# Self-attention softmax: an add on DVE, one exponential on ACT for four heads, and the sums on DVE

## The chip, the cores and the metric

The kernel runs on all 8 cores of one Trainium2 chip, four sequences of the batch of 32 on each core, with no exchange between the cores. The metric is the device time in microseconds of the slowest core. The five engines of a core are named as in the profile: PE (matmuls), ACT (activations), DVE (vector), POOL (GpSimd) and SP (queues the DMAs).

## The reference

Two transformer blocks run over x [32, 100, 256] with a condition vector and a context [32, 361, 192]. Each block does: layernorm with modulation, self-attention with 16 heads, residual; layernorm, cross-attention to the 361 context rows, residual; layernorm, MLP of width 1024 with gelu, residual. Block 0 has heads of 16 features, block 1 heads of 64 features with rotary embedding. Attention is, for both kinds,

```
def _attend(q, k, v):
    sim = jnp.einsum('bhid,bhjd->bhij', q, k) * HD ** (-0.5)
    attn = jax.nn.softmax(sim, axis=-1)
    out = jnp.einsum('bhij,bhjd->bhid', attn, v)
```

The softmax takes the maximum of a row, the exponentials of the differences and their sum; here the division is done later, on the products with the values.

## The kernel before

The engines run their own instruction streams and meet by semaphores. The order of work is written out by hand. Attention is cut into 160 groups, numbered n: a self group has four heads (scores 100 x 4*100), a cross group one head (scores 100 x 361). The groups run in the order: 16 self groups of block 0 (0 to 15), 48 cross groups of block 0, 8 self groups of block 1 (64 to 71), 16 cross groups of block 0, 16 cross groups of block 1, 8 self groups of block 1 (104 to 111), and 48 cross groups of block 1. There are 32 self groups.

Step n of an engine's stream is its part of group n, parts of groups a few steps back, and then the dense steps that a table (`TIMETABLE`) puts at n. In step n:

- PE does the scores of group n (`scores`, lines 1326 to 1367), the transposes of the probabilities of group n-3 (`transposes`, line 1379), the dense steps, and the products with the values for group n-4 and its partner (`values`, line 1426).
- DVE does the maxima of group n, negated (`maximum`, line 983), at the end of a part the reciprocal of its sums for group n-1 (`invert`, line 1004), the copy of the transposed probabilities of group n-3 where the table `ACT_COPIES` doesn't give it to ACT (line 991), and its dense steps.
- ACT does the copy of group n-3 where it is ACT's (line 955), the exponentials of group n (`exponentials`, line 945), and its dense steps. A self group takes four exponentials, each with the head's maximum as bias and an accumulator output into `sums`; the profile shows each as an ACTIVATE and an ACTIVATION_READ_ACCUMULATOR.
- POOL does its dense steps: the reciprocal square roots of the norms (line 714), half of the rotary embedding (`rotate`, lines 726 and 727), the spreading of the reciprocals over a head's features (line 742), and others.

There are two banks of scores in PSUM (`SCORE_BANKS`), three slots of probabilities (`PROBS`) and two banks of transposed probabilities. PE's scores of group n wait until the exponentials of group n-2 are done (`prob_ready`, line 1331), the exponentials of group n until PE has transposed group n-3. `maximum`, `exponentials` and `transposes` of a group follow each other by `sc_ready`, `max_ready` and `prob_ready`.

A part is the set of heads whose products are normalised together: all 16 heads of a sequence in block 0 (four self groups), 8 heads in block 1 (two self groups). Its chain is: reciprocal on DVE (line 1004), spreading on POOL (`r1`, `r2`), transposes on PE (`n1`, `n2`, line 1308), a copy on ACT (line 841), the product on DVE (line 1114), in block 0 a bias on ACT (`b1`, `b2`, line 806), the output product on PE (`o1`, `o2`) and the residual on DVE (line 1122).

Dense steps that the text names: `st` and `nm` are statistics and normalisation of a layernorm (DVE, lines 1009 to 1014 and 1091, with POOL's root between), `t` its transposes (PE, line 1252) and modulation (ACT, line 849); `q`, `k` projections of self-attention, in block 1 with the rotation on ACT (line 786), DVE (lines 1056 and 1058) and POOL; `q2`, `qs` and `ck`, `ks` queries and keys of cross-attention, in block 1 split into two parts by casts on ACT (lines 816 and 826) and differences on DVE (lines 1129 and 1139); `cv` values (ACT, line 911). PE's dense steps share three PSUM banks and wait until the step three before has been read.

Of the kernel before, what the change touches and what calls it, by code (L numbers as in the profile page):

```python
# [18 lines left out]
ALU = mybir.AluOpType  # L19
# [36 lines left out]
SELF_HEADS = 4  # L56
# [311 lines left out]
def spread(ap, shape):  # L368

    return ap.rearrange("p (m o) -> p m o", o=1).broadcast_to(shape)  # L370
# [7 lines left out]
def two_blocks(nc, a, out):  # L378
    plan = Schedule()
    NG = len(plan.groups)  # L380
    with ExitStack() as ctx:
# [3 lines left out]
        def sem(name):  # L385
            return ctx.enter_context(nc.semaphore(name))
# [164 lines left out]
        turned_ready, rinv_ready = sem("turned_ready"), sem("rinv_ready")  # L551
        probT_ready = {"A": sem("probT_by_act"), "D": sem("probT_by_dve")}
        part_ready = sem("part_ready")
        dve_step, pool_step = sem("dve_step"), sem("pool_step")
        CLEARED = 5
        LIN, ACTS, DVES, POOLS = (plan.at[e] for e in "LADP")
# [36 lines left out]
        def features_done(engine, kind, L, s, p):  # L593

            if L == 0:
                engine.wait_ge(act_done, ACTS["b" + kind[1], L, s, p])
            else:
                engine.wait_ge(dve_done, DVES["n" + kind[1], L, s, p])

        def turned_shape(n):  # L600

# [2 lines left out]
        with nc.Block() as block:  # L604
# [170 lines left out]
            def _(act):  # L775
# [159 lines left out]
                def exponentials(n):  # L935
                    L, kind, s, g = plan.groups[n]
                    keys = KEYS_OF[kind]

                    act.wait_ge(max_ready, n + 1)
                    if n >= PROBS:  # L940
                        act.wait_ge(turned_ready, n - PROBS + 1)
                    part, p, _ = plan.part_of(n)
                    for k, h in enumerate(group_heads(L, kind, g)):
                        at_head = h - p * PART_HEADS[L]
                        ins = nc.scalar.activation(prob[:, n % PROBS, k * keys:(k + 1) * keys],  # L945
                                                   score[0:N, n % SCORE_BANKS, k * keys:(k + 1) * keys], ACT.Exp,
                                                   bias=negmax[:, n % PROBS, k:k + 1],
                                                   accum_out=sums[:, part % SUM_SLOTS, at_head:at_head + 1])
                    ins.then_inc(prob_ready, 1)
# [18 lines left out]
            def _(dve):  # L968
# [10 lines left out]
                def maximum(n):  # L979
                    L, kind, s, g = plan.groups[n]  # L980
                    heads, keys = HEADS_OF[kind], KEYS_OF[kind]
                    dve.wait_ge(sc_ready, n + 1)
                    nc.vector.tensor_reduce(negmax[:, n % PROBS, 0:heads],  # L983
                                            score[0:N, n % SCORE_BANKS, 0:heads * keys].rearrange("p (h k) -> p h k", h=heads),
                                            AX_X, ALU.max, negate=True).then_inc(max_ready, 1)

                def copy_turned(n):
                    if plan.copied[n][0] == "D":
# [5 lines left out]
                def invert(n):  # L994

                    part, _, last = plan.part_of(n)
                    if not last:
                        return
                    heads = PART_HEADS[plan.groups[n][0]]
                    if part >= SUM_SLOTS:  # L1000

                        dve.wait_ge(pool_done, POOLS[spread_out(part - SUM_SLOTS)])
                    dve.wait_ge(prob_ready, n + 1)
                    nc.vector.reciprocal(rinv[:, part % SUM_SLOTS, 0:heads], sums[:, part % SUM_SLOTS, 0:heads]).then_inc(rinv_ready, 1)  # L1004

                def variance(srcs, stats_, mv_, veps_, eps):
# [178 lines left out]
            def _(pe):  # L1185
# [140 lines left out]
                def scores(n):  # L1326
                    L, kind, s, g = plan.groups[n]
                    keys = KEYS_OF[kind]
                    if n >= SCORE_BANKS:

                        pe.wait_ge(prob_ready, n - SCORE_BANKS + 1)
                    heads = group_heads(L, kind, g)
                    pair = together(L, s)
                    if kind == "cross":
# [185 lines left out]
```

## Time and profile before

| | |
|---|---|
| median of 3 runs | 546.05 us (545.0 to 546.94) |
| the profiled execution, its time | 544.67 us |
| its span, slowest core (core 3) | 542.8 us; the eight cores 540.5 to 542.8 |
| busy PE | 486.5 us, 90% of the span |
| busy DVE | 334.4 us, 62% |
| busy ACT | 342.4 us, 63% |
| busy POOL | 208.3 us, 38% |
| the chain that ended last, by engine | PE 61%, DVE 17%, ACT 10%, issue 6%, POOL 2% |

Busy shares are means over the span. The self groups run from 25 to 76 us (block 0), from 199 to 227 us and from 333 to 364 us (block 1). The profiled execution's time is 1.9 us more than its span: what lies before the first and behind the last recorded instruction.

### The profile page before, as it was taken

To read this page: it belongs to the slowest core of one execution; us is meant where nothing else is said; L and a number is where in the kernel's file an instruction comes from. 1 tells how busy PE (TensorE), PEld (TensorE's weight loads), DVE (VectorE), ACT (ScalarE), POOL (GpSimd) and SP (SyncE) were. 2 spreads that over 40 slices of the span, in tenths; PEclk is the share of its full clock that TensorE was granted. 3 is DMA by queue.
4 is the path that set the end of the run, shared out by engine and by line. 5 is a ranking of instruction groups with operands and counts; after the bars stand their busy time and mean duration, and the time that the engine had idled before them with its cause. 6 is when DMAs were issued, how large, how long until landed. Compare 5 with 4: busy or idle time off the path is not lost.

```text
span 542.8 us, 10491 instructions; the slowest of 8 cores (540.5 to 542.8 us)
## 1 busy us (share of the span) xinstructions
PE 486.5 (90%) x3480; PEld 402.3 (74%) x3480; DVE 334.4 (62%) x810; ACT 342.4 (63%) x1043; POOL 208.3 (38%) x250
## 2 busy tenths in 40 slices
PE   2799989999997988989698989999889887999986
PEld 2787768777886855778587777787778777877865
DVE  2323546365634662376788767378798796988640
ACT  1358675466784445666678774668774769677833
POOL 3001132334441554335545249353437334335200
PEclk9969989699999898999989999999989999999998
DMA  7940000832100002000000050000000000000000
GB/s 208 284 174 2 9 31 22 289 118 68 31 1 2 0 1 99 1 3 22 0 2 2 7 177 2 2 0 2 22 2 0 2 1 0 2 2 16 0 2 16
DMA packets 8020, 22.03 MB, mean 41 GB/s; under 512 B 972, under 2 KB 4284, under 8 KB 6560
## 3 DMA queue, kind: packets, MB, share of 16 engines
q1 hardware_dynamic: 7968, 21.36, 12.6%
q8 instruction: 30, 0.49, 0.4%
q14 instruction: 22, 0.18, 0.1%
HBM read 20.95 MB, written 0.41 MB: 39 GB/s over the span
## 4 chain that ended last, share of the span: by engine, by line
PE 61%; DVE 17%; ACT 10%; issue 6%; POOL 2%; DMA 2%; SPq 1%; ACTq 0%; DVEq 0%; POOLq 0%
PE dense L1188 35%; PE features_out L1426 7%; PE score L1345 7%; PE turned L1379 6%; PE score L1365 4%; DVE arena L983 3%; DVE kc L1139 3%; ACT arena L945 2%; DMA arena<-in_w_qkv 2%; DVE q_split L1129 2%; DVE arena L1056 1%; ACT q_split L816 1%; ACT kc L826 1%; DVE arena L1122 1%; DVE arena L991 1%
## 5 line engine op out<-in xcount | busy, mean ns | idle before, releaser
L1188 PE MATMUL dense<-arena 128*128 128x200 f32 (+9 forms) x944 | 211.9, 374 | 20.0 <-ACT arena L793 8.9
L1188 PEld LDWEIGHTS dense<-arena 128*128 128x128 f32 (+5 forms) x944 | 160.7, 198 | 45.8 <-issue 15.9
L945 ACT ACTIVATE arena<-score,arena 100x361 f32<-100x361 f32 (+1 forms) x256 | 114.7, 458 | 84.6 <-DVE arena L983 81.6
L983 DVE TENSOR_REDUCE arena<-score 100x1 f32<-100x361 f32 (+1 forms) x160 | 85.2, 534 | 78.9 <-PE score L1345 45.4
L726 POOL TENSOR_TENSOR arena<-arena 128x361 f32<-128x361 f32 (+1 forms) x56 | 60.0, 1072 | 107.8 <-DVE arena L1058 105.9
L1345 PE MATMUL score<-kc,q_split 128*100 128x362 f32 x256 | 77.1, 384 | 6.8 <-ACT arena L945 4.6
L1379 PE MATMUL turned<-arena 100*121 100x100 f32 (+2 forms) x512 | 80.0, 270 | 0.0
L1379 PEld LDWEIGHTS turned<-arena 100*121 100x121 f32 (+2 forms) x512 | 72.8, 177 | 3.7
L1426 PE MATMUL features_out<-arena 121*64 121x100 f32 (+5 forms) x1024 | 60.0, 261 | 4.2 <-issue 2.7
L1426 PEld LDWEIGHTS features_out<-arena 121*64 121x64 f32 (+5 forms) x1024 | 43.0, 125 | 25.0 <-issue 20.7
L727 POOL TENSOR_TENSOR arena<-arena 128x361 f32<-128x361 f32 (+1 forms) x56 | 59.5, 1063 | 4.4
L955 ACT COPY arena<-turned 121x300 f32<-121x300 f32 (+1 forms) x87 | 37.2, 427 | 36.4 <-PE turned L1379 36.0
L714 POOL TENSOR_TENSOR arena<-arena 100x1 f32<-100x1 f32 (+1 forms) x28 | 17.0, 607 | 96.9 <-DVE arena L1014 91.6
L945 ACT ACTIVATION_READ_ACCUMULATOR arena<-score,arena 100x1 f32 x256 | 52.5, 205 | 0.0
L1345 PEld LDWEIGHTS score<-kc,q_split 128*100 128x100 f32 x256 | 36.2, 173 | 21.0 <-ACT arena L945 7.9
L1139 DVE TENSOR_TENSOR kc<-arena,kc 64x361 fp32r<-64x361 f32 x64 | 43.9, 687 | 6.2 <-ACT kc L826 4.7
L1056 DVE TENSOR_TENSOR arena<-arena 128x361 f32<-128x361 f32 (+1 forms) x56 | 36.2, 647 | 16.8 <-ACT arena L786 16.3
L1188 PE MATMUL dense<-ctx_split,ck_split 96*128 96x362 f32 x192 | 41.8, 355 | 3.4 <-DVE ctx_split L1106 2.7
L742 POOL COPY arena<-arena 100x512 f32<-100x512 f32 (+1 forms) x24 | 13.8, 576 | 71.8 <-DVE arena L1004 35.0
L1188 PE MATMUL dense<-cv_split,ctx_split 96*121 96x512 f32 (+1 forms) x144 | 38.5, 405 | 1.9 <-ACT arena L786 1.9
L1188 PEld LDWEIGHTS dense<-ctx_split,ck_split 96*128 96x128 f32 x192 | 33.3, 198 | 5.1 <-issue 3.0
L826 ACT CAST kc<-arena 64x361 fp32r<-64x361 f32 x64 | 31.4, 490 | 8.3 <-POOL arena L727 7.9
(69 smaller groups left out, 541.8 us busy)
## 6 DMA issues: line engine op xcount, KB each, us to landing
arena<-in_w_f SPq DMA_DIRECT2D x4, 1024.0 KB, 13.3
arena<-in_ctxT SPq DMA_DIRECT2D x4, 270.8 KB, 9.3
arena<-in_wada SPq DMA_DIRECT2D x1, 1024.0 KB, 15.2
arena<-in_wmod SPq DMA_DIRECT2D x1, 1024.0 KB, 17.2
arena<-in_w_q SPq DMA_DIRECT2D x1, 1024.0 KB, 4.8
arena<-in_w_k SPq DMA_DIRECT2D x1, 1024.0 KB, 7.9
arena<-in_w_v SPq DMA_DIRECT2D x1, 1024.0 KB, 10.5
arena<-in_w_o SPq DMA_DIRECT2D x1, 1024.0 KB, 13.1
```

Source lines behind the costliest of these rows:

```text
L726: then_wait(nc.gpsimd.tensor_tensor(runs, runs, repeat(cos[:, 0:n], shape), ALU.mult))
L727: nc.gpsimd.tensor_tensor(dst, dst, swapped[:, ri % ROPE_SLOTS, 0:reps * n], ALU.add).then_inc(pool_done, 1)
L826: ins = nc.scalar.copy(split_keys(s, c)[own, t, 0:M], kc1_raw[own, key_chunk(s, c) % RAW_SLOTS])
L945: ins = nc.scalar.activation(prob[:, n % PROBS, k * keys:(k + 1) * keys], score[0:N, n % SCORE_BANKS, k * keys:(k + 1) * keys], ACT.Exp, b ...
L955: nc.scalar.copy(probT[0:p, n % PROBS, 0:width], turned[0:p, n % TRANSPOSE_BANKS, 0:width])\
L983: nc.vector.tensor_reduce(negmax[:, n % PROBS, 0:heads], score[0:N, n % SCORE_BANKS, 0:heads * keys].rearrange("p (h k) -> p h k", h=heads ...
L1056: then_wait(nc.vector.tensor_tensor(sw.rearrange("p (r n) -> p r n", n=n), dst.rearrange("p (r n) -> p r n", n=n), repeat(sin[:, 0:n], [P, ...
L1139: ins = nc.vector.tensor_tensor(keys[others, t, 0:M], kc1_raw[own, key_chunk(s, i) % RAW_SLOTS], keys[own, t, 0:M], ALU.subtract)
L1188: mm = nc.tensor.matmul(out_, stationary, moving, start=(n == 0), stop=(n == len(pairs) - 1))
L1345: mm = nc.tensor.matmul(score[0:N, n % SCORE_BANKS, 0:MR], split_query(L, s, r)[:, part, head], key, start=part == 0, stop=part == 1)
L1379: mm = nc.tensor.transpose(turned[0:mn, n % TRANSPOSE_BANKS, t * N:(t + 1) * N], prob[:, n % PROBS, m0:m0 + mn], ident[0:N, 0:N])
L1426: mm = nc.tensor.matmul(acc, vals, probs, start=start, stop=stop)
```

## The change

For self groups alone, the subtraction of the maxima and the sums leave ACT. DVE, after the maxima of a group, adds them (they are negated) to the scores of all four heads in one instruction that reads PSUM and writes the slot of probabilities in SBUF. It first waits for its own maxima and, in ACT's stead, for PE's transposes of the group three before. ACT then does one exponential over 400 elements in place, with neither bias nor accumulator. DVE sums the 400 probabilities by head in one reduction, in `invert` of the next step, before the reciprocal where one is due. PE may reuse a bank of scores as soon as the add has read it. Cross groups keep their instructions; where they take a slot of probabilities or sums from a self group they wait for its sums.

```
+        def wait_score_read(engine, n):
+            if plan.groups[n][1] == "self":
+                engine.wait_ge(shifted_ready, self_groups(n + 1))
+            else:
+                engine.wait_ge(prob_ready, n + 1)
...
@@ exponentials(n), ACT
+                    if kind == "self":
+                        act.wait_ge(shifted_ready, self_groups(n + 1))
+                        nc.scalar.activation(probs_of(n), probs_of(n), ACT.Exp).then_inc(prob_ready, 1)
+                        return
                     act.wait_ge(max_ready, n + 1)
                     if n >= PROBS:
                         act.wait_ge(turned_ready, n - PROBS + 1)
+                        if plan.groups[n - PROBS][1] == "self":
+                            act.wait_ge(sums_ready, self_groups(n - PROBS + 1))
                     part, p, _ = plan.part_of(n)
+                    if part >= SUM_SLOTS and not plan.part_of(n - 1)[0] == part:
+                        act.wait_ge(rinv_ready, part - SUM_SLOTS + 1)
...
@@ maximum(n), DVE, behind the tensor_reduce of line 983
+                    if kind == "self":
+                        if n >= PROBS:
+                            dve.wait_ge(turned_ready, n - PROBS + 1)
+                        dve.wait_ge(max_ready, n + 1)
+                        shape = [N, heads, keys]
+                        nc.vector.tensor_tensor(probs_of(n).rearrange("p (h k) -> p h k", h=heads),
+                                                score[0:N, n % SCORE_BANKS, 0:heads * keys].rearrange("p (h k) -> p h k", h=heads),
+                                                spread(negmax[:, n % PROBS, 0:heads], shape), ALU.add).then_inc(shifted_ready, 1)
...
@@ invert(n), DVE
+                    if plan.groups[n][1] == "self":
+                        dve.wait_ge(prob_ready, n + 1)
+                        nc.vector.tensor_reduce(sums_of(n), probs_of(n).rearrange("p (h k) -> p h k", h=SELF_HEADS), AX_X, ALU.add)\
+                          .then_inc(sums_ready, 1)
                     if not last:
                         return
...
-                    dve.wait_ge(prob_ready, n + 1)
+                    if plan.groups[n][1] == "self":
+                        dve.wait_ge(sums_ready, self_groups(n + 1))
+                    else:
+                        dve.wait_ge(prob_ready, n + 1)
...
@@ scores(n), PE
-                        pe.wait_ge(prob_ready, n - SCORE_BANKS + 1)
+                        wait_score_read(pe, n - SCORE_BANKS)
```

`self_groups(n)` counts the self groups among the first n groups, `sums_of(n)` is the place of a group's four sums in `sums`.

## Rows read from the trace of the kernel before

**Rows 1.** Busy time by engine in stretches A and C: us, PE, PEld, DVE, ACT, POOL.

```profile
33.00:76.00 43.00, 40.81 (x346) 31.43 (x346) 17.97 (x42) 31.89 (x152) 4.56 (x9) 0.95 0.03 9
...
333.00:368.00 35.00, 34.84 (x276) 27.07 (x272) 21.82 (x55) 22.55 (x93) 19.20 (x22) 1.00 0.01 2
```

**Rows 2.** What PE waited for, whole span: us in total, times, longest us.

```profile
PE score L1365 <- POOL arena L727: 4.0, 2, 2.0
...
PE score L1365 <- ACT arena L945: 0.5, 1, 0.5
```

**Rows 3.** Groups of instructions by line and shape, ACT: busy us, mean ns, idle before.

```profile
L945 ACT ACTIVATE arena<-score,arena 100x361 f32<-100x361 f32 x128 | 72.3, 565 | 63.4 <-DVE arena L983 60.5 <-PE turned L1379 1.9
...
L945 ACT ACTIVATE arena<-score,arena 100x100 f32<-100x100 f32 x128 | 42.5, 352 | 21.2 <-DVE arena L983 21.0
...
L955 ACT COPY arena<-turned 100x400 f32<-100x400 f32 x21 | 10.3, 493 | 8.4 <-PE turned L1379 8.4
```

**Rows 4.** Groups of instructions by line and shape, DVE.

```profile
L983 DVE TENSOR_REDUCE arena<-score 100x4 f32<-100x400 f32 x32 | 18.2, 569 | 32.8 <-PE score L1365 32.8
...
L1056 DVE TENSOR_TENSOR arena<-arena 128x400 f32<-128x400 f32 x24 | 18.1, 752 | 11.2 <-ACT arena L786 11.1
...
L1114 DVE TENSOR_TENSOR arena<-features_out,arena 128x400 f32<-128x400 f32 x16 | 9.1, 568 | 9.6 <-PE features_out L1426 7.3 <-ACT arena L841 2.2
```

**Rows 5.** Order of time on ACT from 39 us: start us, us, engine, line, operation.

```profile
39.88 0.35 ACT L945 ACTIVATE arena<-score,arena 100x100 f32<-100x100 f32 x1
...
41.16 0.51 ACT L955 COPY arena<-turned 100x400 f32<-100x400 f32 x1
41.53 0.39 ACT L945 ACTIVATE arena<-score,arena 100x100 f32<-100x100 f32 x1
```

**Rows 6.** Order of time on DVE at the end of stretch A; in brackets idle before.

```profile
66.22 0.25 DVE L1004 RECIPROCAL arena<-arena 100x16 f32<-100x16 f32 x1 [1.44 <-ACT arena L945]
...
67.72 0.18 DVE L1012 BATCH_NORM_AGGREGATE arena<-arena 100x2 f32<-100x6 f32 x1
67.94 0.15 DVE L1014 TENSOR_SCALAR arena<-arena 100x1 f32<-100x1 f32 x1
68.01 0.56 DVE L983 TENSOR_REDUCE arena<-score 100x4 f32<-100x400 f32 x1
68.89 0.50 DVE L1091 TENSOR_SCALAR arena<-arena 100x256 f32<-100x256 f32 x1 [0.32 <-POOL arena L714]
```

**Rows 7.** Order of time at the start of stretch B, all engines.

```profile
199.97 0.57 DVE L983 TENSOR_REDUCE arena<-score 100x4 f32<-100x400 f32 x1 [1.18 <-PE score L1365]
...
202.41 1.20 POOL L726 TENSOR_TENSOR arena<-arena 128x400 f32<-128x400 f32 x1 [3.54 <-DVE arena L1058]
...
207.07 0.92 PE L1365 MATMUL score<-arena 64*100 64x100 f32 x8 [2.04 <-POOL arena L727]
```

**Rows 8.** Order of time at the end of stretch C, all engines.

```profile
355.11 0.57 DVE L983 TENSOR_REDUCE arena<-score 100x4 f32<-100x400 f32 x1 [0.29 <-PE score L1365]
...
357.32 0.42 DVE L1122 TENSOR_TENSOR arena<-dense,arena 100x256 f32<-100x256 f32 x1 [0.42 <-PE dense L1188]
...
362.60 0.57 DVE L1114 TENSOR_TENSOR arena<-features_out,arena 128x400 f32<-128x400 f32 x1 [0.27 <-ACT arena L841]
...
365.31 0.53 DVE L983 TENSOR_REDUCE arena<-score 100x1 f32<-100x361 f32 x1
...
365.87 0.56 ACT L945 ACTIVATE arena<-score,arena 100x361 f32<-100x361 f32 x1
...
367.51 0.53 DVE L983 TENSOR_REDUCE arena<-score 100x1 f32<-100x361 f32 x1 [1.68 <-PE score L1345]
...
367.97 1.25 PE L1188 MATMUL dense<-ctx_split,ck_split 96*128 96x362 f32 x6 [0.16 <-ACT arena L841]
```

**Rows 9.** The chain that ended last, two of its pieces on ACT: start us, us, what.

```profile
68.61 1.34 ACT arena L945 x8
...
360.94 1.17 ACT arena L945 x7
```

More of the change, by code:

```diff
@@ L553, in two_blocks @@
         part_ready = sem("part_ready")
+        shifted_ready, sums_ready = sem("shifted_ready"), sem("sums_ready")
         dve_step, pool_step = sem("dve_step"), sem("pool_step")
@@ L598, in features_done, with self_groups, sums_of @@
                 engine.wait_ge(dve_done, DVES["n" + kind[1], L, s, p])
+        def self_groups(n):
+            return sum(kind == "self" for _, kind, _, _ in plan.groups[:n])
+        def wait_score_read(engine, n):
[3 more added lines that the diff above has]
+                engine.wait_ge(prob_ready, n + 1)
+        def sums_of(n):
+            L, kind, s, g = plan.groups[n]
+            part, p, _ = plan.part_of(n)
+            heads = [h - p * PART_HEADS[L] for h in group_heads(L, kind, g)]
+            return sums[:, part % SUM_SLOTS, heads[0]:heads[-1] + 1:heads[1] - heads[0]]
         def turned_shape(n):
```

## The prediction

> **What bounds the kernel now.** I first read two of the three stretches in which the self-attention groups run [rows 1]: A (groups 0 to 15, block 0, to 76 us) and C (groups 104 to 111, block 1); B (groups 64 to 71, from 199 us) lies between. The reader is to see that PE is busy for 40.8 of 43 us in A and for 34.8 of 35 in C, that ACT has much to do in A (31.9 us) and less in C (22.6), and that DVE looks free, 18.0 of 43 us in A. These shares invite the change. The second view, what PE waited for, takes much of the invitation back [rows 2]: in the whole run PE's score products of the self groups stood still for the exponentials once, for 0.5 us, and for the rotation on POOL twice, 4.0 us together. The third view is the order of time at the places where the chain that ended last leaves PE [rows 6 to 9]. At the end of A it runs through ACT and DVE in turn, at the start of B from DVE over POOL to PE, and at the end of C along DVE with hardly a gap and over ACT back to PE at 367.97. There a microsecond more on DVE is a microsecond more of the whole.
>
> **What each piece costs.** One exponential of 100x100 takes 352 ns [rows 3], with an accumulator read behind it that overlaps the next: from the first of a group at 39.88 to the copy behind all four at 41.16 is 1.28 us [rows 5]. What replaces them is one exponential over 400 elements. Its nearest row is the 100x400 copy, 493 ns, its upper bound the exponential of 361 elements with bias and accumulator, 565 ns [rows 3]. I take 0.50, being nearer to the copy (no bias operand, no accumulator), and the copy's distance to the next instruction, 0.37 us (41.16 to 41.53) [rows 5]. ACT so gives back 0.91 us a group, 29 us over the 32 groups.
>
> DVE gets two instructions a group. The add reads scores in PSUM and maxima in SBUF and writes 400 elements: the normalisation of line 1114 has such operands and this width, 568 ns [rows 4]. The sum reads 400 elements in SBUF: the maximum of this shape takes 569 ns from PSUM. I take 0.57 for both. An instruction that needs nothing of the one before starts about 0.08 before that ends (67.94 plus 0.15, the maximum at 68.01), one that waits for it about 0.04 after (67.72 plus 0.18, next at 67.94) [rows 6]. So the add, which waits for its maximum, moves what is behind it by 0.61, the sum by 0.49: 1.10 us a group, 35 us in all; the reciprocal at the end of a part now waits for the sum too, 0.1 more. The upper bound of either is the rotation's product of two SBUF operands, 752 ns on average [rows 4], 0.18 more for each instruction. The lower bound on the time is nothing, where DVE was idle anyhow.
>
> On the spread between 568 and 752 the Trainium skill has a rule, on its page SBUF — State Buffer, section Who interferes with whom: a VectorE instruction with two SBUF inputs contends with a reading GpSimd, one with at most one SBUF input does not, and a tensor_reduce never does on this chip. By it a group costs 1.10, by the row of line 1056 it would be 1.46; the row of line 1114, one operand in PSUM, agrees with the rule. Against the change speaks the page VectorE: DVE Perf Modes, section Rules for kernel authors, which calls tensor_reduce the slowest VectorE operation and advises restructuring; by the rows the reduction, 569 ns, is no dearer than the product, 568.
>
> Two waits get shorter. PE may overwrite a score bank once the add is done, 0.61 us after the maximum, where it was 0.04 + 1.28 + about 0.1. And the probabilities are ready 0.04 + 0.57 + 0.04 + 0.50 = 1.15 us after the maximum, 0.3 sooner. I cost the first at what PE lost by it, 0.5 us at most [rows 2]. The add also waits for the transposes of three groups before; that costs nothing, as PE issues them right behind the scores that the maximum needs, and they run while DVE takes it. Behind the waiting add stand that step's sum, copy and dense steps on DVE.
>
> **Stage by stage**, with program order kept on each engine.
>
> A. PE works without a pause up to about 52 us, and the longer DVE steps lie beside it. The place that counts is the last layernorm of the first pair. Behind the output product of sequence 1, DVE does a reciprocal (66.22), a copy, the residual, statistics, maximum 13 (68.01) and then the normalisation nm/0/1/1 (68.89), for which PE's transposes and then ACT's modulation t wait [rows 6]. Add 12 and sum 11 fall for the most part into the 1.44 us in which DVE waited for exponentials before 66.22; 0.2 is left. Behind maximum 13 come add 13 and sum 12, 1.10. Less the 0.32 that nm waited for POOL, it starts about 1.0 later. ACT's t is queued behind exponentials 13 and 14; as these get shorter it starts some 0.6 later, and PE's query product with it. I take +0.55.
>
> B. After the scores of group 64 DVE takes the maximum at 199.97, then a reciprocal, a copy and two rotations. POOL starts on the first at 202.41, having waited 3.54 us for DVE, and releases PE's scores at 207.07, which had waited 2.04 us [rows 7]. The add of group 64 stands between maximum and rotations, so all this moves by 0.61. The later adds and sums of B lie beside PE, which from there has work up to 233 us. +0.6.
>
> C. From maximum 110 at 355.11, DVE is idle for 0.42 us before 357.32 and 0.27 before 362.60, and then no more until maximum 113 (365.31) is done [rows 8]. Added up to there: add 110 and sum 109 (1.10), add 111 and sum 110 (1.10), sum 111 (0.49), 0.1 for a reciprocal: 2.8, less 0.7 of idle time, so maximum 113 comes some 2.0 later. The 1.68 us idle behind it (before 367.51) would swallow most of this for DVE. But ACT's exponential 113 (365.87) needs that maximum, and behind it on ACT stand a key cast, the copy of line 841 that frees the bank for PE's product at 367.97, a value copy and the query casts that DVE needs next. All of them move by 2.0. I take +2.0.
>
> Sum: 0.55 + 0.6 + 2.0 = 3.15 us. The profiled execution took 544.67 (542.8 of span and 1.9 around it), so 547.8; the median of the three runs, 546.05, lies 1.4 above it, so I predict 549.0 for a median.
>
> **Rivals.**
> *ACT's relief wins (faster).* The chain carries exponentials of self groups in four pieces at the end of A and one in C, such as 1.34 us at 68.61 and 1.17 at 360.94 [rows 9]. At 0.50 each, with the adds hidden, that gives back 0.8 a piece, 4.0 in all, less B's 0.6: 542.6. For it speaks that DVE stood idle for 25 us of A and has to take in 16 times 1.10 there. It decides when a group's add is done before ACT comes free from the group ahead. Against it: DVE's order puts each add and sum ahead of the residuals and norms that the chain awaits. 0.15.
> *C's delay is swallowed (no change).* If ACT's exponential 113 isn't what holds the chain, only what outlasts the 1.68 us remains, 0.4; with A at 0 and B at 0.6 that is +1.0: 547.0. 0.21.
> *Contention (slower still).* If add and sum pay the 0.18 of line 1056 each, a group costs 1.46, a third more: 0.9 + 0.8 + 3.0, so 550.8. 0.10, low because of line 1114.
> *My forecast*: 0.54, with a range of its own from 547.7 to 550.8.
>
> **Range and chances.** A measurement of this kernel tells about 0.3% (1.6 us) from no change, so slower begins at 547.7. My forecast and contention are slower, but for a thin edge: 0.62. The swallowed delay and that edge are the same: 0.23. Relief is faster: 0.15. The range leaves out the far half of the relief case and what lies well beyond contention: 543.6 to 552.2.
>
> **What would show it.** On ACT the 128 exponentials of 100x100 are gone, 32 of 100x400 near 0.50 stand there; on DVE 32 adds and 32 sums near 0.57. Busy DVE goes from 334 us to about 369. In B POOL's first rotation starts 3.05 us after maximum 64 instead of 2.44. In C maximum 113 starts 12.2 us after maximum 110 instead of 10.2. At the end of A nm/0/1/1 starts some 2.0 us after maximum 13, not 0.9. I am wrong if these distances stay, if add or sum is far from 0.57, or if the stretch of A shrinks.

## The result, and the profile after

The changed kernel takes 559.95 us, the median of 5 runs; the profiled execution took 558.81 us, with a span of 557.0. Beside it the kernel before took 546.94 us, and the ratio is 1.0229, 95% interval [1.0172, 1.0286]. A second timing of the same instructions (among the last experiments) gave 1.0184 [1.0161, 1.0207]. Slower was forecast, but by 3 us and not by 10 to 13: the range ended at 552.2. In some executions of most kernels one die, or a pair of neighbouring cores, shows a lower granted clock than the rest; these are left out of the comparisons except where the text says otherwise, here three of the changed kernel's five, so that this ratio rests on two.

The pieces themselves first. Groups of instructions by line and shape in the changed kernel, DVE and ACT: busy us, mean ns of one, idle before.

```profile
L1022 DVE TENSOR_TENSOR arena<-score,arena 100x400 f32<-100x400 f32 x32 | 18.4, 575 | 4.2 <-PE turned L1426 1.1 <-DVE arena L1013 0.5
...
L1039 DVE TENSOR_REDUCE arena<-arena 100x4 f32<-100x400 f32 x32 | 17.9, 559 | 0.4 <-ACT arena L961 0.4
...
L961 ACT ACTIVATE arena<-arena 100x400 f32<-100x400 f32 x32 | 17.1, 536 | 45.7 <-DVE arena L1022 45.6
...
L1103 DVE TENSOR_TENSOR arena<-arena 128x400 f32<-128x400 f32 x24 | 16.4, 682 | 9.6 <-ACT arena L805 9.5
```

The add takes 575 ns, the sum 559, the one exponential 536; forecast were 0.57, 0.57 and 0.50 us. The rotation product of line 1103, from whose 752 ns the upper bound came, takes 682 here, so add and sum didn't meet its contention. Busy DVE went from 334 to 367 us (forecast 369), busy ACT from 342 to 317. So no piece was mispriced by much.

Then the places. End of stretch A on DVE, core 3 (answers to [rows 6]; lines 1013, 1022, 1039 and 1138 are maximum, add, sum and normalisation):

```profile
69.45 0.56 DVE L1013 TENSOR_REDUCE arena<-score 100x4 f32<-100x400 f32 x1
70.12 0.57 DVE L1022 TENSOR_TENSOR arena<-score,arena 100x400 f32<-100x400 f32 x1
70.61 0.56 DVE L1039 TENSOR_REDUCE arena<-arena 100x4 f32<-100x400 f32 x1
71.09 0.40 DVE L1138 TENSOR_SCALAR arena<-arena 100x256 f32<-100x256 f32 x1
```

Add 13 and sum 12 stand between maximum 13 and the normalisation, which starts 1.64 us after that maximum, before 0.88, forecast 2.0 (less the 0.32 of POOL that the forecast itself takes off in its account of A, 1.7). Start of stretch B, core 3 (answers to [rows 7]):

```profile
201.63 0.57 DVE L1013 TENSOR_REDUCE arena<-score 100x4 f32<-100x400 f32 x1 [1.18 <-PE score L1412]
...
204.64 1.20 POOL L745 TENSOR_TENSOR arena<-arena 128x400 f32<-128x400 f32 x1 [4.10 <-DVE arena L1105]
...
209.30 1.17 PE L1412 MATMUL score<-arena 64*100 64x100 f32 x8 [2.61 <-POOL arena L746]
```

POOL's first rotation starts 3.01 us after maximum 64 (before 2.44, forecast 3.05), and PE's scores wait 2.61 us where they waited 2.04. End of stretch C, core 3, DVE and POOL (answers to [rows 8]):

```profile
361.37 0.58 DVE L1013 TENSOR_REDUCE arena<-score 100x4 f32<-100x400 f32 x1 [0.29 <-PE score L1412]
...
366.34 1.39 DVE L1186 TENSOR_TENSOR kc<-arena,kc 64x361 fp32r<-64x361 f32 x2
366.39 0.94 POOL L761 COPY arena<-arena 100x512 f32<-100x512 f32 x1 [5.48 <-PE dense L1355]
...
371.04 0.97 POOL L745 TENSOR_TENSOR arena<-arena 128x361 f32<-128x361 f32 x1 [2.58 <-DVE arena L1105]
371.26 1.14 DVE L1103 TENSOR_TENSOR arena<-arena 128x361 f32<-128x361 f32 x1
...
374.34 0.20 DVE L1051 RECIPROCAL arena<-arena 100x8 f32<-100x8 f32 x1 [0.46 <-DVE arena L1039]
...
374.90 0.52 DVE L1013 TENSOR_REDUCE arena<-score 100x1 f32<-100x361 f32 x1
```

Maximum 113 starts 13.53 us after maximum 110; before 10.20, forecast 12.2. Some 1.1 of the excess of 1.3 us is in three rows: the difference of line 1186 takes 1.39 us (1.07 before), the rotation product of line 1103 takes 1.14 (0.74 before), both with POOL at work beside them, and the reciprocal starts 0.46 us behind its sum, where the forecast had put 0.1. Before, the rotation product stood beside POOL too, core 3:

```profile
362.47 0.96 POOL L726 TENSOR_TENSOR arena<-arena 128x361 f32<-128x361 f32 x1 [0.78 <-DVE arena L1058]
363.09 0.74 DVE L1056 TENSOR_TENSOR arena<-arena 128x361 f32<-128x361 f32 x1
```

When it started there, POOL's instruction had 0.34 us left; in the changed kernel it has 0.75 left. The difference, 0.41, is what the product takes longer (0.40).

So each delay is there, the one at the end of C larger than forecast; over the whole stretches A (maxima 5 to 16) takes 0.9 us more on most cores, B (63 to 72) 0.5. What is not in the forecast shows in the clock. Span and mean granted TensorE clock of cores, changed kernel:

```profile
core 0: 557.0 us, clock 0.930
core 1: 552.1 us, clock 0.944
...
core 5: 549.8 us, clock 0.950
```

Before, all eight cores lay within 540.5 to 542.8 us at 0.949 to 0.959. Core 0 against core 1 in A, busy time by engine, the third column from the end being the granted clock:

```profile
54.00:62.00 8.00, 6.80 (x42) 4.98 (x43) 5.29 (x14) 2.19 (x5) 2.22 (x4) 0.59 0.01 4
62.00:70.00 8.00, 8.00 (x58) 6.32 (x57) 3.52 (x8) 2.53 (x10) 0.00 (x0) 0.77 0.04 12
...
76.00:85.00 9.00, 8.94 (x32) 7.42 (x33) 4.34 (x9) 3.40 (x10) 0.00 (x0) 0.50 0.01 2
```

```profile
54.00:62.00 8.00, 6.62 (x56) 4.80 (x55) 5.90 (x15) 3.46 (x8) 2.20 (x4) 1.00 0.00 0
62.00:70.00 8.00, 7.46 (x80) 5.59 (x78) 6.72 (x16) 4.05 (x15) 0.02 (x1) 1.00 0.06 16
...
76.00:85.00 9.00, 7.54 (x61) 5.44 (x60) 4.91 (x11) 5.52 (x15) 4.45 (x6) 0.81 0.15 46
```

On core 0 the clock falls to the lower of its two levels, 1.2 of 2.4 GHz, at 55 us and again at 76 us. PE on core 0 at these two places, with the idle time ahead in brackets:

```profile
55.20 1.81 PE L1235 MATMUL dense<-arena 128*100 128x256 f32 x4 [1.38 <-ACT arena L825]
56.94 1.65 PE L1412 MATMUL score<-arena 64*100 64x100 f32 x8
...
76.06 0.90 PE L1299 MATMUL dense<-arena 100*128 100x100 f32 x4 [1.07 <-DVE arena L1138]
76.75 1.91 PE L1235 MATMUL dense<-arena 128*100 128x256 f32 x4
78.59 1.65 PE L1412 MATMUL score<-arena 64*100 64x100 f32 x8
```

The same scores take 0.94 us at the full level. Ahead of both falls PE stood still: 1.38 us for the bias on ACT (1.27 before), 1.07 us for the normalisation that DVE now does later (before, PE had no wait above 0.4 us in this place). Maxima 5 to 16 take 45.0 us on core 0 and 35.9 on core 1.

The cores that didn't fall at 55 us lost too: the median core of an execution takes 551.2 us on average, before 542.5. Two places show it. Core 1 stands at 0.81 from 76 to 85 us, and between maxima 16 and 30 it takes 33.2 us, against 30.0 on most cores before; six of the eight cores lose 1.5 to 3.2 us there, before two of eight. And between maxima 92 and 100, where no self group runs, all eight cores take 30.8 us (29.0 to 29.3 before). PE there on core 0 before and on core 1 of the changed kernel:

```profile
288.32 0.54 PE L1252 MATMUL dense<-arena 100*128 100x100 f32 x4 [1.68 <-DVE arena L1091]
...
289.82 0.74 PE L1426 MATMUL features_out<-arena 121*64 121x100 f32 x12
```

```profile
294.52 0.53 PE L1299 MATMUL dense<-arena 100*128 100x100 f32 x4 [1.68 <-DVE arena L1138]
...
296.00 1.18 PE L1473 MATMUL features_out<-arena 121*64 121x100 f32 x12
```

PE's wait is 1.68 us in both. The clock falls behind it on all eight cores of the changed kernel (0.82 between maxima 95 and 97) and on none before.

Two accounts of the loss follow, which the experiments name theory 1 and theory 2. Theory 1: DVE's longer steps delay what the chain waits for, and nothing more. Theory 2: beside that, PE's new and longer waits bring TensorE's clock down behind them, on some cores in each execution, and the slowest of eight cores sets the time.

For telling them apart one number serves throughout: a straight line through all cores of a kernel's runs, span over mean granted clock, read at a clock of 0.95. It is what the kernel takes at an equal clock. In the 93 runs of the kernel before (744 core spans) it is 543.9 us, with 3.9 us for each 0.01 of clock, and 543.7 to 544.2 from the runs on each of the five chips used; in 7 runs of the full change (both timings together) it is 548.5, with 4.3.

### The profile page after: what moved, and what is told of

It is laid out like the page before. It is cut to its first block, busy times and chain, and to the rows that moved or that the text cites. A ratio compares the mean times of both kernels' runs of the same rounds, so it can differ in the third digit from the quotient of the medians.

```text
span 557.0 us, 10334 instructions; the slowest of 8 cores (549.8 to 557.0 us)
## 1 busy us (share of the span) xinstructions
PE 497.2 (89%) x3480; PEld 411.4 (74%) x3480; DVE 367.2 (66%) x874; ACT 316.7 (57%) x819; POOL 208.3 (37%) x250
## 4 chain that ended last, share of the span: by engine, by line
PE 61%; DVE 19%; ACT 10%; issue 6%; POOL 2%; DMA 2%; SPq 1%; DVEq 0%; ACTq 0%; POOLq 0%
PE dense L1235 35%; PE features_out L1473 7%; PE score L1392 6%; PE turned L1426 6%; PE score L1412 5%; DVE arena L1013 4%; DVE kc L1186 3%; DMA arena<-in_x 2%; DVE arena L1103 2%; ACT q_split L835 1%; DVE q_split L1176 1%; ACT arena L975 1%; PE dense L1299 1%; ACT arena L868 1%; DVE arena L1105 1%
## 5 line engine op out<-in xcount | busy, mean ns | idle before, releaser
L1235 PE MATMUL dense<-arena 128*128 128x200 f32 (+9 forms) x944 | 218.1, 382 | 20.9 <-ACT arena L812 8.0
L1235 PEld LDWEIGHTS dense<-arena 128*128 128x128 f32 (+5 forms) x944 | 166.3, 204 | 47.5 <-issue 17.4
L975 ACT ACTIVATE arena<-score,arena 100x361 f32<-100x361 f32 x128 | 72.3, 565 | 64.8 <-DVE arena L1013 63.9
L1103 DVE TENSOR_TENSOR arena<-arena 128x361 f32<-128x361 f32 (+1 forms) x56 | 35.0, 624 | 13.5 <-ACT arena L805 12.9
L961 ACT ACTIVATE arena<-arena 100x400 f32<-100x400 f32 x32 | 17.1, 536 | 45.7 <-DVE arena L1022 45.6
L1412 PEld LDWEIGHTS score<-arena 64*100 64x100 f32 x256 | 27.2, 179 | 13.2 <-issue 9.9
```

The source lines that it names most:

```text
L1103: then_wait(nc.vector.tensor_tensor(sw.rearrange("p (r n) -> p r n", n=n), dst.rearrange("p (r n) -> p r n", n=n), repeat(sin[:, 0:n], [P, ...
L1235: mm = nc.tensor.matmul(out_, stationary, moving, start=(n == 0), stop=(n == len(pairs) - 1))
L1412: mm = nc.tensor.matmul(score[0:N, n % SCORE_BANKS, k * keys:(k + 1) * keys], query[rows_], key[rows_], start=True, stop=True)
```

## Experiments

All ratios are to the kernel before on the same chip. "At 0.95" is the number just described, in us.

| run | ratio, 95% interval | at 0.95 | mean clock |
|---|---|---|---|
| full change | 1.0229 [1.0172, 1.0286] | 549.0 | 0.945 |
| full change again | 1.0184 [1.0161, 1.0207] | 548.2 | 0.942 |
| only A | 1.0109 [1.0083, 1.0134] | 545.3 | 0.950 |
| only B | 1.0115 [1.0070, 1.0159] | 546.3 | 0.951 |
| only C | 1.0037 [1.0013, 1.0061] | 545.8 | 0.952 |
| add only | 1.0089 [1.0053, 1.0124] | 546.8 | 0.954 |
| sum only | 1.0004 [0.9967, 1.0041] | 546.0 | 0.957 |
| groups 7 and 8 only | 0.9998 [0.9976, 1.0020] | 543.8 | 0.954 |
| only C, copies on ACT | 1.0027 [1.0003, 1.0050] | 544.6 | 0.952 |
| full change, 4 fillers | 1.0127 [1.0083, 1.0171] | 548.4 | 0.950 |
| before, 4 fillers | 1.0051 [1.0029, 1.0072] | 545.3 | 0.952 |
| before, 16 fillers | 1.0023 [0.9991, 1.0056] | 548.1 | 0.966 |
| only A, filled | 1.0056 [1.0034, 1.0078] | 545.7 | 0.953 |
| only B, filled | 1.0040 [1.0011, 1.0069] | 544.7 | 0.951 |
| before, 5 sized fillers | 0.9925 [0.9898, 0.9953] | 544.0 | 0.964 |
| before, 7 sized fillers | 0.9906 [0.9868, 0.9944] | 543.9 | 0.967 |
| full change, 10 sized fillers | 1.0012 [0.9990, 1.0034] | 547.7 | 0.963 |

**Which part, which stretch.** The change was made to depend on sets of groups, one for the add and one for the sum:

```
+ADD_MOVED = [...]
+SUM_MOVED = [...]
...
-                    if kind == "self":
+                    if added(n) and summed(n):
                         act.wait_ge(shifted_ready, adds_to(n + 1))
                         nc.scalar.activation(probs_of(n), probs_of(n), ACT.Exp).then_inc(prob_ready, 1)
                         return
...
+                        if added(n):
+                            ins = nc.scalar.activation(dst, dst, ACT.Exp, accum_out=total)
+                        elif summed(n):
+                            ins = nc.scalar.activation(dst, scores_of, ACT.Exp, bias=top)
```

Only A (both sets 0 to 15):

> Only the 16 self groups of block 0 (0 to 15, stretch A) take the new form, the other 16 the old one. Theory 1 (DVE's longer steps delay what the chain waits for, and nothing else happens): the changed kernel's traces show about +1.0 us between maxima 11 and 16 on most cores, so the time is before + 1.0 us (ratio 1.002), all eight spans within 3 us of one another, granted clock as before (0.95 to 0.96). Theory 2 (PE's new waits in A are followed by stretches at the lower of TensorE's two clock levels): +2 to +3 us on most cores, for the clock between 76 and 85 us, and +6 to +9 us where it falls at 55 to 66 us too, as on core 0 of the changed kernel; time before + 6 us (ratio 1.008 to 1.016), one or two cores with a clock 0.01 to 0.02 lower than the rest.

Only B (64 to 71):

> Only the 8 self groups 64 to 71 (stretch B) take the new form. Theory 1: +1.2 us (0.85 between maxima 63 and 66, the rest to 70), ratio 1.002. Theory 2: +1.2 and another +1.8 us between maxima 92 and 100, where no self group stands but the clock fell in the changed kernel: ratio 1.005. If the stretch behind B is as long as before here, its +1.8 comes from the shift that A gave it and not from B.

Only C (104 to 111):

> Only the 8 self groups 104 to 111 (stretch C) take the new form. Theory 1: the distance from maximum 110 to maximum 113 goes from 10.2 to 13.5 us as in the changed kernel, with 4.3 us between maxima 108 and 120, so before + 4 us (ratio 1.008) at an unchanged clock. Theory 2 (C's loss too is in part PE at the lower clock level behind new waits): the mean ns of the dense and score products between maxima 108 and 120 rises. The forecast on record had +2.0 for C: a ratio of 1.004 would bear that out.

Only the add, in all 32 groups:

> All 32 self groups, but only the subtraction moves to DVE: ACT still takes four exponentials with accumulators, from the differences in SBUF, and DVE does no sums. Theory 1: each DVE step is 0.61 to 0.68 us longer instead of 1.10 to 1.2, ACT's steps stay as long and start 0.6 us later: A +0.9, B +0.65, C +1 to +2, so before + 3 us (ratio 1.005), under half of the full change's 1.023. Theory 2: PE waits longer for the probabilities than in the full change (1.9 us from maximum to the last exponential instead of 1.15), so the clock falls at least as often: ratio 1.015 or more.

Only the sum, in all 32 groups:

> All 32 self groups, but only the sums move to DVE: ACT takes four exponentials with the maxima as bias and without accumulators, DVE adds nothing. Theory 1 (DVE's delays, 0.49 to 0.56 us a group on DVE, and no wait of the exponentials for an add): A +0.4, B 0, C +1.5: ratio 1.003. Theory 2: the waits of PE in A and B hang on the add, so few more falls of the clock than before, slowest core within 4 us of the median one: ratio 1.003 to 1.006. Rival (each part costs about half): 1.010, as the add alone had 1.0089 and both 1.0229.

The cores of the run with A alone:

```profile
core 0: 539.2 us, clock 0.962
core 1: 551.3 us, clock 0.938
...
core 4: 541.8 us, clock 0.962
core 5: 551.0 us, clock 0.934
```

This is theory 2 in one view: with the same instructions core 0 is as fast as the kernel before (539.2 us against 540.5 to 542.8), and core 1 is 12 us slower. Cores 1, 2 and 5 fell to the lower level behind the wait of 1.38 us at 55 us (maxima 9 to 11 in 9.2 us instead of 4.6), and again behind the next waits. In all four runs of this kernel the slowest core took 551 us, while the median core took 544.3. B shows it too: on core 0 maxima 66 to 70 took 18.3 us instead of 12.9, at a clock of 0.58 from 208 to 228 us, and the slowest cores of its runs took 549.5 to 556.5. Its ratio, 1.0115, is above what either theory had said (1.002 and 1.005). The stretch between maxima 92 and 100 takes its 1.6 us more with B alone too, as theory 2's expectation had it: the clock falls behind PE's 1.68 us there on six of eight cores, and on none with the add alone or the sum alone, whose wait there is as long. So theory 2 is incomplete: the clock can fall behind a wait that the change neither made nor lengthened, and what decides it there isn't shown. C spreads little, 543.7 to 545.2 in the profiled execution, and cost what the forecast gave it: a ratio of 1.0037 is 2.0 us. Theory 1's 4 us there is refuted: C alone takes 3.0 to 3.8 us more between maxima 108 and 120, and on most cores 1 to 2 of it are given back behind 120. At the equal clock A, B and C cost 1.4, 2.4 and 1.9 us.

Add alone and sum alone cost 2.9 and 2.1 us at the equal clock, 5.0 together, and 4.6 is what both cost in one kernel: on DVE they nearly add up. Theory 1 had said 3 and 2. In the ratios the add stands out: 1.0089 is above theory 1's 1.005 and below theory 2's 1.015, since its slowest cores fall as well (552.7 us at 0.941 on one, 542.0 at 0.959 on another); the sum alone, 1.0004, has only three runs to go by, and its interval rules out only the rival's 1.010.

**Is DVE what counts in C?** The four copies that DVE does for these groups go to ACT:

```
-    ... 103 106 107 110 111 ...
+    ... 103 104 105 106 107 108 109 110 111 ...
```

> Only stretch C (groups 104 to 111) takes the new form, and the transposed probabilities of groups 104, 105, 108 and 109 are copied by ACT instead of DVE. The run with C alone had a ratio of 1.0037, and 13.18 us from maximum 110 to maximum 113 (10.2 before). Theory 1 (DVE's chain sets the end of C): two copies of 0.56 us fewer between these maxima, so about 12.1 us, and 1 us of the 2 come back: ratio 1.002. Rival (ACT's exponential and the copies behind it set the end): ACT is later by as much, ratio 1.004 or more.

Maximum 113 now starts 12.25 us after maximum 110 (13.18 with C alone), and at the equal clock the time falls from 545.8 to 544.6. This speaks for DVE's order setting the end of C, as the forecast had it. The ratio, 1.0027, is between the two expectations and its interval holds both; by it alone nothing is decided.

**Is the longer wait alone enough?** Only groups 7 and 8 change:

> Only two of the 32 self groups, 7 and 8 of block 0, take the new form: those whose sum and add stand ahead of the product that PE's first output product (sequence 0) waits for at 55 us. PE's wait there should be 1.38 us, as where all of block 0 has the new form, instead of 1.27. Theory 1 (only DVE's delays count): at most +0.2 us, ratio 1.000. Theory 2 (PE's longer wait is followed by the lower of the two clock levels on some cores): on about one core in five the granted clock falls to 0.50 behind this wait, maxima 9 to 11 take 9.2 us instead of 4.6 there, and in most runs one core at least of the eight is hit, so the slowest core is 3 to 7 us later: ratio 1.006 to 1.011.

PE's wait at 55 us is 1.38 us on all eight cores, as meant:

```profile
55.12 1.08 PE L1259 MATMUL dense<-arena 128*100 128x256 f32 x4 [1.38 <-ACT arena L841]
56.13 0.94 PE L1436 MATMUL score<-arena 64*100 64x100 f32 x8
```

And no core fell, and none of 88 core spans is over 548 us. Theory 2 missed here: 0.11 us more in this one wait costs nothing by itself. In the traces whose 16 groups all have the new form (changed kernel, A alone, the repeat) 7 of 24 cores fell at this place, with the old form (before, B alone, C alone) 1 of 24. What else in A is needed for the fall isn't settled; the second new wait, 1.07 us at 76 us, is missing in this run too, and there a core that had fallen at 55 us fell again (core 0 lost 4.4 of its 9.1 us behind that wait).

**Filling PE's waits.** The direct test leaves every instruction of the change in place and gives PE something to do where it would stand still. Ahead of a step's wait for its input, with its bank already free, it multiplies the identity matrix by itself into that bank, which the step then overwrites:

```
+                def fill(out_, count):
+                    if count:
+                        wait_load("ident")
+                    for _ in range(count):
+                        nc.tensor.matmul(out_[0:N, 0:N], ident[0:N, 0:N], ident[0:N, 0:N], start=True, stop=True)
...
                     free_bank(step)
+                    fill(ps, FILL.get(name_of(step), 0))
```

and in the scores of two groups likewise. First four places, in both kernels:

> The full change, but PE doesn't stand still in four of its waits: ahead of them it multiplies the identity matrix by itself into the bank that it is to write next (10 products of 100 columns ahead of the output product of sequence 0, 3 ahead of that of sequence 1, 14 and 15 ahead of the scores of groups 64 and 65); these products are overwritten and add nothing to the result. Theory 1: DVE's delays are all there as before, so the ratio stays near 1.023. Theory 2: the granted clock stays at 1.00 from 55 to 70 us on all cores and the stretch behind the scores of group 65 is shorter; the slowest core comes to within 3 us of the median core: ratio 1.012 to 1.016.

> The kernel before with the same four fillers. Theory 2: no core of before fell at 55 us, so nothing is gained there; about 1 us where the clock was 0.71 and 0.87 behind the scores of group 65: ratio 0.997 to 1.000. Theory 1: the fillers stand in waits, so no change, ratio 1.000. A ratio above 1.002 would say that the fillers themselves delay PE, and then the run of the full change with fillers has to be read with that.

The full change came down to 1.0127, inside what theory 2 had said. One of its six executions, 558.5 us, had a pair of cores at a mean clock of 0.92 and is counted in this ratio, though not in the column at 0.95; the other five took 552.1 to 553.0 us, which is a ratio of about 1.009, still further from theory 1's 1.023. The fillers themselves cost the kernel before 0.5%, more than either theory had said: one product takes 0.18 us and not 0.12, so 14 and 15 of them outlast the waits. On all eight cores the clock stayed at 1.00 at 55 us. Then many places in the kernel before:

> The kernel before with fillers of 6 to 20 products in fourteen dense steps and two scores that wait 0.9 to 4 us for other engines. A core of before has a mean granted clock of 0.954 over 542 us, that is some 25 us lost at the lower level. Theory 2: these stretches follow PE's waits, and most of them are gone: clock 0.97 to 0.98, ratio 0.975 to 0.99. Theory 1 (the waits don't matter for the clock): clock 0.95 as before, ratio 1.000 to 1.004, what the fillers delay.

The mean clock rose to 0.966, the time didn't fall: at the equal clock the fillers cost 4.2 us, what was to be gained. One stood ahead of a step that doesn't wait. The clock rises when PE's waits are filled, against theory 1's 0.95, but less than theory 2's 0.97 to 0.98, and theory 2's ratio missed. With counts by the measured 0.18 us:

> The kernel before with fillers as in the run with fourteen dense steps and two scores, but sized by what one took there (0.18 us a product, two passes of 0.09) to stay below each wait, and the one that stood ahead of a step which didn't wait put ahead of the one that does (1 to 13 products each). Theory 2 (the low clock follows PE's waits): clock 0.965 to 0.97 as in that run, and now without the 4 us that the fillers delayed PE: 3 to 6 us faster than before, ratio 0.990 to 0.995. Theory 1 (the clock isn't bound to the waits): ratio 1.000.

> The full change with the same sized fillers, 12 products ahead of the scores of group 65 and 4 more ahead of the transposes of the second pair's modulation in block 0 (waiting 1.07 us for DVE at 76 us). Theory 2: the granted clock no longer falls at 55 and at 76 us on the cores, maxima 5 to 16 take 36 us on all cores instead of 36 to 45, and the difference to the kernel before with fillers is DVE's part alone, +4 to +5 us: ratio 0.998 to 1.004 against the unchanged kernel. Theory 1: ratio 1.015 or more.

Both give no ratio, as nearly all their executions had pairs of cores at about 0.81 for part of the span. The one execution of the kernel before without such a pair took 538.83 us. So the fillers were cut to fewer places, and A and B alone were filled:

> Only stretch A (groups 0 to 15) takes the new form, and PE fills part of the three waits that this made or lengthened there: 5 products of the identity ahead of the first output product (wait 1.38 us), 1 ahead of the second (0.54) and 4 ahead of the second pair's transposes (1.07). Theory 2: with the waits filled the clock doesn't fall at 55 and 76 us; the slowest core comes down from 551.3 to 546 to 547 us, ratio 1.001 to 1.004 instead of 1.0109, what DVE's 0.9 us and the fillers cost. Theory 1: 1.0109 stays.

> Only stretch B (groups 64 to 71) takes the new form, and PE fills part of its waits for POOL's rotations: 9 products ahead of the scores of group 64 (wait 1.99 us), 12 ahead of those of group 65 (2.61, before 2.05). Theory 2: the slow stretch behind the scores of group 65 is gone, maxima 66 to 70 take 11 to 12 us on all cores, and the ratio falls from 1.0115 to 1.002 or less (DVE's 0.5 us, less what the clock lost there in the unchanged kernel too). Theory 1: 1.0115 stays.

> The full change once more, the same instructions, for more undisturbed runs of it: ratio 1.017 to 1.029 as measured, slowest core 557, median core 550 to 551. If the parts add up (1.0109, 1.0115 and 1.0037), 1.026.

> The kernel before, with fillers only ahead of five dense steps whose waits of 1.3 to 2.8 us stand ahead of stretches at the lower clock level (at 172, 288, 312, 390 and 456 us): 13, 7, 7, 5 and 13 products. Theory 2: 3 to 4 of the 25 us that a core loses at the lower level come back, ratio 0.993 to 0.996. Theory 1: 1.000.

PE in the run with A alone, filled, core 5 (line 1291 is the filler):

```profile
53.22 1.05 PE L1291 MATMUL dense<-arena 100*100 100x100 f32 x10
54.76 1.08 PE L1266 MATMUL dense<-arena 128*100 128x256 f32 x4 [0.49 <-ACT arena L848]
55.77 0.94 PE L1452 MATMUL score<-arena 64*100 64x100 f32 x8
```

The wait is 0.49 us where it was 1.38, and the clock from 56 to 62 us is 1.00 on all eight cores (0.50 on three of eight unfilled). The ratio falls from 1.0109 to 1.0056, half of the loss; theory 2 had hoped for 1.001 to 1.004. Seven of the eight cores are still at 0.81 to 0.89 between 76 and 85 us, which this filling didn't prevent. B filled falls from 1.0115 to 1.0040, where theory 2 had hoped for 1.002 or less, with maxima 66 to 70 in 11.6 us on all eight cores and a clock of 1.00 from 208 to 228 us on core 0. Theory 1 is refuted by both: nothing of the change was taken away. The kernel before with five fillers takes 0.9925, a little less than theory 2 had said. The repeat of the full change, 1.0184, is below the 1.026 that A, B and C give when added up: the slowest core of a run is one core, and their losses needn't meet on it. Two of its cores:

```profile
core 2: 557.9 us, clock 0.931
...
core 4: 548.3 us, clock 0.950
```

Last, everything together, and the kernel before with the two scores of B filled as well:

> The full change with fillers at the five places of the last run of the kernel before (ratio 0.9925) and at those of the runs of A alone and B alone. Theory 2: what the change costs beside the same kernel before with fillers is DVE's part, 4 to 5 us, so 0.9925 + 0.008, a ratio of 0.999 to 1.003 against the unfilled kernel before, instead of 1.018 to 1.023 unfilled: most of the loss is paid back with every instruction of the change in place. Theory 1: fillers give the change what they gave the kernel before, -4 us, ratio 1.011 to 1.015.

> The kernel before with fillers at those five places and 9 products each ahead of the scores of groups 64 and 65 (waits of 1.99 and 2.05 us). Theory 2: the stretch at the lower level behind group 65 goes too (maxima 66 to 70 in 10.9 us on all cores instead of 12.6): 1 us more than with five places, ratio 0.988 to 0.992. Rival: the fillers there delay the scores by what they gain, ratio 0.9925 again.

With its waits filled the full change takes 1.0012 [0.9990, 1.0034], as theory 2 had said and theory 1 not (1.011 or more). It still has every instruction of the change, at the equal clock it is at 547.7 against 548.5, and its slowest core takes 545.9 us on average instead of 556.9. The kernel before with seven fillers takes 542.50 us against 546.71, 0.9906: faster than both kernels, by the clock alone (0.967 against 0.954; at the equal clock 543.9 against 543.9). The interval holds the rival's 0.9925 too. So the fillers gave the kernel before 5.0 us on its slowest core (545.5 to 540.5) and the full change 11.0. The 6.0 between them are the part of the change's loss that filling waits takes away. The change is still 5.4 us behind the filled kernel before (which has no fillers in A), near to the 4.6 that it costs at the equal clock. Core 0, from 395 to 410 us in the kernel before, and about the same work in the filled one, whose maxima come 1.7 us earlier at the start of this stretch and 3.8 at its end:

```profile
395.00:410.00 15.00, 12.75 (x62) 10.98 (x61) 12.58 (x25) 8.10 (x23) 8.18 (x8) 0.77 0.00 2
```

```profile
390.00:405.00 15.00, 11.78 (x85) 10.28 (x82) 13.86 (x31) 11.27 (x31) 6.17 (x6) 1.00 0.00 1
```

The wait that lies just ahead of this fall wasn't filled: it is 1.85 us at 398 us in the kernel before and 1.97 in the filled one. What the fillers shortened is a wait some 8 us earlier, from 1.33 to 0.16 us. So filling waits keeps the clock up here, but which wait brings which fall is not shown.

## Why the prediction was wrong

The slowest core took 545.5 us on average over the runs of before and 556.9 over those of the full change, 11.4 more. The equal clock accounts for 4.6 of it (543.9 to 548.5). Nearly all of the rest is the clock of the slowest core, 0.9485 before and 0.9324 after: 1.6 hundredths by 4.1 us (between the two lines' 3.9 and 4.3) are 6.6. The two make 11.2. The forecast's sum of 3.15 us had only the first, and 1.5 too little of it.

- *The pieces* (0.57, 0.57, 0.50): near, measured 0.575, 0.559, 0.536. Contention on add and sum, the third rival, didn't come.
- *A, +0.55*: the place was right; 0.9 us between maxima 5 and 16 where the clock stayed up, 1.4 for A alone at the equal clock.
- *B, +0.6*: 0.5 us between maxima 63 and 72, POOL's rotation 3.01 us after the maximum as forecast. B alone costs 2.4 at the equal clock. Of the other 1.9, 0.7 stand between maxima 72 and 73 (5.25 us instead of 4.55); the sum alone shows the same 5.25, so the forecast's "the later adds and sums of B lie beside PE" missed this. The rest isn't settled.
- *C, +2.0*: maximum 113 came 3.3 us later and not 2.0, but behind group 120 some came back, and C alone costs 1.9; that the total fits is luck in part. Most of the 1.3 us too many came from two-operand instructions already there, which now meet more of POOL's, and a gap of 0.46 us. The Trainium skill, page SBUF — State Buffer, section Who interferes with whom, has a VectorE instruction with two SBUF inputs contend with a GpSimd instruction that reads SBUF. The trace agrees in the rows of C (1.39 for 1.07, 1.14 for 0.74). The forecast asked this of the new instructions only, and not of the old ones that they push against POOL.
- *The step that failed*: "less the 0.32 that nm waited for POOL, it starts about 1.0 later" and "PE's query product with it. I take +0.55" treat a later start of PE as that much time. A wait of PE was priced at its own length, and the clock stood in no term of the sum. In this kernel a wait can cost more, as the clock is at its lower level behind some of them: core 0 lost 10 us between maxima 5 and 16, where a core that kept its clock there lost 0.9. PE's wait at 55 us, behind which core 0 fell first, is not in the forecast's account of A at all; it was 1.27 us long before the change. The Trainium skill, page TensorE: Matmul & The Clock Gate, section Part 1: The HAM clock gate, says that the half rate is the array's default and that activity releases it. The fillers agree as to activity (mean clock 0.967 for 0.954); which level is the default no run here shows. The profile of before had the sign of it: its cores stood at 0.949 to 0.959. At the line's 3.9 us for a hundredth, the 4.6 hundredths that are missing on average are an estimated 18 us, and not the 25 that the experiments started from; filling seven waits brought back 5.0 of them on the slowest core.
- *The metric*: the typical core was missed too. The median core went from 542.5 to 551.2 us, 8.7 more and not 3.15: the delays, and the clock from 76 us and behind maximum 95. On top of that, with falls at 55 us on some cores only, the slowest of eight takes nearly always one of them: it went from 545.5 to 556.9.
- *Relief* (0.15) and *swallowed delay* (0.21): neither. ACT gave back its 25 us busy and the kernel had no use for them.

Left open: why a core falls at one wait and the next core, with the same waits in the same trace, doesn't; why groups 7 and 8 alone don't bring it about; why the clock falls behind maximum 95 at a wait as long as before; and what keeps the clock down from 76 us with the waits filled.

## What to carry to other kernels

Price a change not only by what it delays but by the waits it gives the matmul engine: list PE's longer waits before and after, here those of a microsecond and more, and read the granted clock behind each, on every core, and also where the change touches nothing. Where a run's time is its slowest core, look at the spread of the cores before forecasting from one. Where waits can't be taken away, cheap products into a bank about to be overwritten kept the clock up here, worth 0.9% of the kernel before, once they were few, sized by their measured duration and shorter than the wait.

## What the hardware showed beyond this

A filler product of 100x100 in f32 shows as two matmul records and takes 0.18 us, 50% above what I had taken from the scores, 0.94 us for eight records. With fillers in 16 places, sized to the waits, 12 of 32 pairs of neighbouring cores stood at about 0.81 for part of the span, against 3 of 92 in the kernel before on the same chip; with seven places, on another chip, none of 28. The sum alone, without a filler and on the chip of the 16 places, had 16 of 56. What sets that off wasn't tried.
